# Layer norms of a last stage: weights centred once, squares summed on ScalarE, scale and residual in one instruction

### What does this kernel compute?

```python
def _layernorm(x, axis=-1, eps=1e-05):
    m = jnp.mean(x, axis=axis, keepdims=True)
    v = jnp.var(x, axis=axis, keepdims=True)
    return (x - m) / jnp.sqrt(v + eps)
...
        kvt = jnp.cumsum(k * v, axis=-2) * denom
        vhat = q * kvt
        return jnp.einsum('bse,fe->bsf', vhat, Wo)
...
        w = weight * scale_weight[:, None]
        out = jnp.einsum('bsi,oi->bso', x, w) + bias
...
    x = x + _layernorm(_L1_attn_ref(_layernorm(x, axis=-1), L1_attn_Wq, L1_attn_Wk, L1_attn_Wv, L1_attn_Wo), axis=-1)
    x = x + _layernorm(_L1_ffn_ref(_layernorm(x, axis=-1), L1_ffn_weight, L1_ffn_scale_weight, L1_ffn_bias), axis=-1)
```

### Which lines change?

Since a layer norm subtracts the mean over the 256 outputs, the columns of the output weights, of the second weights and of the bias are centred once, during the expert stage (`centre`); both products then have mean zero in every row. ScalarE squares their rows and adds the squares up into one number per row (`sum_squares`), and VectorE turns these into the variance plus eps (`scales`). One `scalar_tensor_tensor` scales a tile of a product and adds the residual. The norm in between, of the sum with the residual, keeps `bn_stats`.

```diff
+            def centre():
...
+                dve.tensor_reduce(means[:, 0:2 * DC], wof, AX.X, ALU.add).then_inc(centre_step, 1)
+                dve.tensor_reduce(means[:, 2 * DC:2 * DC + 1], bias, AX.X, ALU.add).then_inc(centre_step, 1)
+                dve.wait_ge(centre_step, 2)
+                dve.tensor_scalar(means, means, 1.0 / D, None, ALU.mult).then_inc(centre_step, 1)
+                dve.wait_ge(centre_step, 3)
+                dve.tensor_tensor(wof, wof, means[:, 0:2 * DC].unsqueeze(2).to_broadcast([P, 2 * DC, D]), ALU.subtract)\
+                    .then_inc(centred, 1)
+                dve.tensor_tensor(bias, bias, means[:, 2 * DC:2 * DC + 1].to_broadcast([P, D]), ALU.subtract)\
+                    .then_inc(centred, 1)
...
             for n in range(EARLY, LATE - 1):
                 hidden(n, n % 2)
+                if n == EARLY + 2:
+                    centre()
...
-            def o_stats(b):
-
-                k = done[2]
-                for x in range(NJ):
-                    if x % 2 == 0:
-                        dve.wait_ge(o_done, 2 * b + x // 2 + 1)
-                    step(dve.bn_stats(lnst[:, x], pair(mflat[x // 2])[:, x % 2]))
-                for x in range(NJ):
-                    dve.wait_ge(ln_step, done[0] - 3)
-                    step(dve.bn_aggr(lnm[:, k + x], lnst[:, x]))
-                dve.wait_ge(ln_step, done[0])
-                dve.tensor_scalar(lnv[:, k:k + 4], lnm[:, k:k + 4, 1], EPS, None, ALU.add).then_inc(ln_var, 1)
...
+            def scales(ready, count, k, b, kind):
+
+                dve.wait_ge(ready, count)
+                dve.tensor_scalar(lnv[:, k:k + NJ], sumsq[:, kind, b], 1.0 / D, EPS, ALU.mult, ALU.add).then_inc(ln_var, 1)
...
             def make_x3(b, stats):
...
                 for x in range(NJ):
-                    dve.tensor_scalar(lnout[:, m, x], pair(mflat[x // 2])[:, x % 2], lnm[:, k + x, 0:1],
-                                      lnr[:, k + x:k + x + 1], ALU.subtract, ALU.mult).then_inc(o_used, 1)
+                    dve.scalar_tensor_tensor(out=x3[:, m, x], in0=pair(mflat[x // 2])[:, x % 2], scalar=lnr[:, k + x:k + x + 1],
+                                             in1=x2n[:, m, x], op0=ALU.mult, op1=ALU.add).then_inc(o_used, 1)
                 dve.wait_ge(o_used, NJ * (b + 1))
-                dve.wait_ge(x2n_loaded[m], 16 * (b // 2 + 1))
-                dve.tensor_tensor(x3[:, m], lnout[:, m], x2n[:, m], ALU.add).then_inc(x3_ready, 1)
-                dve.wait_ge(x3_ready, b + 1)
                 return ln_stats(x3[:, m])
...
             def make_x4(b, stats):
...
-                ln_apply(lnout[:, m], lnout[:, m], stats)
-                dve.wait_ge(ln_step, done[0])
...
-                dve.tensor_tensor(x4[:, m], lnout[:, m], x3[:, m], ALU.add).then_inc(x4_ready, 1)
+                for x in range(NJ):
+                    ins = dve.scalar_tensor_tensor(out=x4[:, m, x], in0=fout[:, m, x], scalar=lnr[:, k + x:k + x + 1],
+                                                   in1=x3[:, m, x], op0=ALU.mult, op1=ALU.add)
+                ins.then_inc(x4_ready, 1)
...
             for b in range(B + 1):
                 if b < B:
-                    of_o = o_stats(b)
+                    of_o = scales(o_squared, 2 * b + 2, done[2], b, 0)
                 if b and b != B - 1:
 
-                    of_f = ffn_stats(b - 1)
+                    take_ffn(b - 1)
                 if b < B:
                     of_x3 = make_x3(b, of_o)
                 if b == B - 1:
-                    of_f = ffn_stats(b - 1)
+                    take_ffn(b - 1)
                 if b + 1 < B:
                     running_sums(b + 1, 0)
+                if b:
+                    of_f = scales(f_squared, 2 * b, done[2], b - 1, 1)
                 if b < B:
                     ln_apply(xn3[:, b % 2], x3[:, b % 2], of_x3, xn3_ready)
...
+            def sum_squares(kind, b, jj, rows, done):
+
+                for x in range(2):
+                    ins = act.activation(squares[:, kind, 2 * jj + x], rows[:, x], ACT.Square,
+                                         accum_out=sumsq[:, kind, b, 2 * jj + x:2 * jj + x + 1])
+                ins.then_inc(done, 1)
...
             for b in range(B):
+                o_squares(b)
+                if b:
+                    f_squares(b - 1)
                 if b + 1 < B:
                     keys(b + 1, 0)
                     keys(b + 1, 1)
...
+            f_squares(B - 1)
...
             pe.wait_ge(y_out, NT + JOBS)
+            pe.wait_ge(centred, 2)
```

More of the change, by code:

```diff
@@ L252, in sandwich @@
         vh = carve(2, DC, S)
-        lnout = carve(2, NJ, D)
+        fout = carve(2, NJ, D)
+        squares = carve(2, NJ, D)
         x4 = carve(2, NJ, D)
@@ L348, in sandwich @@
         o_used = sem("o_used")
-        x3_ready = sem("x3_ready")
+        centred = sem("centred")
+        centre_step = sem("centre_step")
+        o_squared = sem("o_squared")
+        f_squared = sem("f_squared")
         xn3_ready = sem("xn3_ready")
@@ L373, in sandwich @@
         ffn_banks = [work[3], flat[0]]
+        sumsq = sb("sumsq", [P, 2, B, NJ])[:]
+        means = sb("means", [P, 2 * DC + 1])[:]
         X2_FROM = 2
@@ L1109, in _ @@
             chain(dve.tensor_scalar(jobi.bitcast(mybir.dt.int32), jobe, float(E - 1), None, ALU.min))
+            def centre():
+                last = Body(H - 1)
+                for w in (3, 4):
+                    dve.wait_ge(freed[last.BANK["lt", w]], last.turn(("lt", w)) + 1)
+                dve.wait_ge(bias_loaded, 16)
+                wof = wofT.rearrange("p w c d -> p (w c) d")
+                dve.tensor_reduce(means[:, 0:2 * DC], wof, AX.X, ALU.add).then_inc(centre_step, 1)
[7 more added lines that the diff above has]
+                    .then_inc(centred, 1)
             for n in range(3, EARLY):
@@ L1176, in pair @@
                 return bank[:, 0:2 * D].rearrange("p (x d) -> p x d", x=2)
-            def o_stats(b):
-                k = done[2]
-                for x in range(NJ):
-                    if x % 2 == 0:
-                        dve.wait_ge(o_done, 2 * b + x // 2 + 1)
-                    step(dve.bn_stats(lnst[:, x], pair(mflat[x // 2])[:, x % 2]))
-                for x in range(NJ):
-                    dve.wait_ge(ln_step, done[0] - 3)
-                    step(dve.bn_aggr(lnm[:, k + x], lnst[:, x]))
-                dve.wait_ge(ln_step, done[0])
-                dve.tensor_scalar(lnv[:, k:k + 4], lnm[:, k:k + 4, 1], EPS, None, ALU.add).then_inc(ln_var, 1)
+            def scales(ready, count, k, b, kind):
+                dve.wait_ge(ready, count)
+                dve.tensor_scalar(lnv[:, k:k + NJ], sumsq[:, kind, b], 1.0 / D, EPS, ALU.mult, ALU.add).then_inc(ln_var, 1)
                 done[1] += 1
-                done[2] += 4
+                done[2] += NJ
                 return k, done[1]
@@ L1197, in make_x3, with take_ffn @@
                 k, count = stats
+                dve.wait_ge(x2n_loaded[m], 16 * (b // 2 + 1))
                 dve.wait_ge(ln_rstd, count)
                 for x in range(NJ):
-                    dve.tensor_scalar(lnout[:, m, x], pair(mflat[x // 2])[:, x % 2], lnm[:, k + x, 0:1],
-                                      lnr[:, k + x:k + x + 1], ALU.subtract, ALU.mult).then_inc(o_used, 1)
+                    dve.scalar_tensor_tensor(out=x3[:, m, x], in0=pair(mflat[x // 2])[:, x % 2], scalar=lnr[:, k + x:k + x + 1],
+                                             in1=x2n[:, m, x], op0=ALU.mult, op1=ALU.add).then_inc(o_used, 1)
                 dve.wait_ge(o_used, NJ * (b + 1))
-                dve.wait_ge(x2n_loaded[m], 16 * (b // 2 + 1))
-                dve.tensor_tensor(x3[:, m], lnout[:, m], x2n[:, m], ALU.add).then_inc(x3_ready, 1)
-                dve.wait_ge(x3_ready, b + 1)
                 return ln_stats(x3[:, m])
-            def ffn_stats(b):
+            def take_ffn(b):
                 m = b % 2
@@ L1213, in ffn_stats @@
                     if b == 0:
-                        dve.wait_ge(bias_loaded, 16)
-                    dve.tensor_tensor(lnout[:, m, 2 * jj:2 * jj + 2], pair(ffn_banks[jj]),
+                        dve.wait_ge(centred, 2)
+                    dve.tensor_tensor(fout[:, m, 2 * jj:2 * jj + 2], pair(ffn_banks[jj]),
                                       bias.unsqueeze(1).to_broadcast([P, 2, D]), ALU.add).then_inc(f_used, 1)
-                dve.wait_ge(f_used, 2 * b + 2)
-                return ln_stats(lnout[:, m])
             def make_x4(b, stats):
                 m = b % 2
-                ln_apply(lnout[:, m], lnout[:, m], stats)
-                dve.wait_ge(ln_step, done[0])
+                k, count = stats
+                dve.wait_ge(ln_rstd, count)
                 if b >= 2:
                     dve.wait_ge(x4_stored[m], 16 * (b // 2))
-                dve.tensor_tensor(x4[:, m], lnout[:, m], x3[:, m], ALU.add).then_inc(x4_ready, 1)
+                for x in range(NJ):
```

(13 more changed lines are left out.)

### What did one profiled run look like?

One profiled execution on the slowest core, in us unless ns is written; L12 is line 12 of the kernel. 1 busy time (PEld: TensorE's weight loads), 2 busy tenths in 40 slices (PEclk: granted clock), 3 DMA queues, 4 the chain that ended last, 5 costly groups with the idle time before them and its releaser, 6 DMA issues.

```text
span 1202.8 us, 21673 instructions
## 1 busy us (share of the span) xinstructions
PE 1136.4 (94%) x7828; PEld 833.7 (69%) x7828; DVE 765.1 (64%) x2120; ACT 598.5 (50%) x1432; POOL 235.8 (20%) x271
## 2 busy tenths in 40 slices
PE   5989999999999999999999999999879999997984
PEld 3677786877878778787787877877546666563543
DVE  4776677877768777686777867784501111494786
ACT  5656656556576565755756657565323333331110
POOL 4212111121122221122212122110310001350111
PEclk9989999999999999999999999999989999998997
DMA  9000000000000000000000000035711110121012
GB/s 310 15 1 15 14 1 19 1 19 19 2 18 2 19 18 2 19 1 19 19 2 19 2 19 6 1 111 184 279 54 44 49 44 32 52 79 53 1 36 70
DMA packets 44231, 50.17 MB, mean 42 GB/s; under 512 B 3448, under 2 KB 39936, under 8 KB 44000
## 3 DMA queue, kind: packets, MB, share of 16 engines
q1 hardware_dynamic: 41488, 41.57, 10.7%
q0 software_dynamic: 2640, 7.21, 1.8%
HBM read 36.45 MB, written 12.32 MB: 41 GB/s over the span
## 4 chain that ended last, share of the span: by engine, by line
PE 87%; DVE 8%; issue 2%; POOL 1%; ACT 1%; DMA 1%; POOLq 0%; DVEq 0%; ACTq 0%
PE work L1667 19%; PE work L1973 10%; PE work L1761 10%; PE work L1685 10%; PE readp L1776 9%; PE memp L1798 6%; PE memp L1992 5%; PE work L1711 3%; PE work L1737 3%; PE work L1697 3%; PE work L1749 2%; PE memp L2178 1%; PE memp L1984 1%; PE work L1721 1%; DVE lnst L938 1%
## 5 line engine op out<-in xcount | busy, mean ns | idle before, releaser
L551 POOL TENSOR_TENSOR arena<-arena,ones_s 128x512 f32<-128x512 f32 x128 | 135.4, 1063 | 621.8 <-ACT arena L1296 429.3
L1667 PE MATMUL work<-arena,wqkv 128*128 128x512 f32 x512 | 240.9, 603 | 0.7 <-ACT arena L1269 0.7
L1317 ACT ACTIVATE arena<-readp,rden 64x128 f32<-64x128 f32 x448 | 162.0, 362 | 68.7 <-DVE rden L720 62.6
L1667 PEld LDWEIGHTS work<-arena,wqkv 128*128 128x128 f32 x512 | 90.0, 191 | 81.5 <-issue 76.6
L1973 PE MATMUL work<-arena 128*128 (+1 forms) x312 | 140.5, 592 | 0.6 <-issue 0.6
L726 DVE SCALAR_TENSOR_TENSOR delta<-readp,rden,arena 64x128 f32<-64x128 f32 x384 | 134.5, 350 | 9.6
L1296 ACT COPY arena<-work 128x512 f32<-128x512 f32 x128 | 74.7, 583 | 124.4 <-PE work L1667 124.0
L793 DVE SCALAR_TENSOR_TENSOR arena<-arena 128x512 f32<-128x512 f32 (+1 forms) x192 | 90.8, 508 | 62.4 <-POOL arena L551 38.4
L968 DVE TENSOR_TENSOR arena<-arena,work 128x512 f32<-128x512 f32 x39 | 26.8, 687 | 162.8 <-ACT arena L1489 162.8
L1776 PEld LDWEIGHTS readp<-mem,arena 128*128 128x128 f32 x896 | 113.0, 192 | 24.3 <-issue 23.2
L1685 PE MATMUL work<-wqkv,arena 128*128 128x128 f32 x1024 | 127.8, 278 | 0.0
(11 more groups left out here) (182 smaller groups left out, 1542.1 us busy)
## 6 DMA issues: line engine op xcount, KB each, us to landing
arena<-in_L_ffn_w_gate_up_dram SPq DMA_DIRECT2D x8, 1024.0 KB, 14.3
arena<-in_L_ffn_w_down_dram SPq DMA_DIRECT2D x8, 512.0 KB, 12.3
arena<-rows_by_expert SPq DMA_DIRECT2D x23, 128.0 KB, 2.0
outputs_by_expert<-arena POOLq DMA_DIRECT2D x23, 128.0 KB, 2.0
arena<-in_L_attn_x_dram SPq DMA_DIRECT2D x4, 512.0 KB, 5.5
wqkv<-in_L_attn_Wq_dram SPq DMA_DIRECT2D x16, 128.0 KB, 2.5
wqkv<-in_L_attn_Wk_dram SPq DMA_DIRECT2D x16, 128.0 KB, 2.5
wqkv<-in_L_attn_Wv_dram SPq DMA_DIRECT2D x16, 128.0 KB, 2.6
```

Source lines behind the costliest of these rows:

```text
L551: pool.tensor_tensor(plus1[:, qk], raw[:, qk, g], ones_s[:].to_broadcast([P, S]), ALU.add).then_inc(plus1_done[c], 1)
L1317: ins = act.activation(fromm[own(r + p), g % 2, jj + r], readp[r][o, p, 0:DK], ACT.Copy, scale=rden[o, i % 2, b:b + 1])
L1667: ins = pe.matmul(w[:], wqkv[:, m, qk, x], xT[:, x, g], start=(x == 0), stop=(x == DC - 1))
```

### How fast was the old version?

| | before |
|---|---|
| time, median of 3 runs | 1204.02 us (1202.7 to 1204.91) |
| profiled execution: its own time | 1204.57 us |
| profiled execution: span | 1202.8 us |
| TensorE matmul busy | 1136.4 us (94%) |
| VectorE busy | 765.1 us (64%) |
| ScalarE busy | 598.5 us (50%) |
| GpSimd busy | 235.8 us (20%) |
| granted TensorE clock, mean | 0.981 of full speed |

### Faster or slower?

Run time went down by 1.1%.

| | before | after |
|---|---|---|
| time, median | 1203.94 us (1202.7 to 1204.91) | 1191.34 us (1190.46 to 1192.36) |
| ratio, 95% interval | | 0.9892 (0.9878 to 0.9906) |
| profiled execution: own time, span | 1204.57, 1202.8 us | 1190.61, 1188.9 us |

The account below looks back on a forecast made before the run. VectorE's norms and TensorE were taken to nearly tie in the last stage, with TensorE's 20.4 us the period afterwards. Periods 5.7 us plus tail 4.0 us gave 9.7 us saved: 1194.3 us, range 1189.5 to 1198.5.

Parts of the forecast that it names:

- VectorE's path sets the period, and TensorE will after the change: Last stage: TensorE waits for VectorE's running sums behind its norms; VectorE falls to about 13 us, then TensorE sets the period.
- VectorE's work: Last stage, per period: VectorE loses 3.4 + 1.9 + 1.1 = 6.4 us and falls to about 13 us.
- The first norm's fused step: Last stage, each batch's first norm: one pass estimated at 1.5 us replaces 3.4 us of scaling and residual.
- TensorE's floor at 20.4 us, so 2.6 us a period: Last stage, two periods of 23 us: TensorE's 20.4 us then sets the period, so each gains about 2.6 us.
- nearly tie: Last stage, full periods: VectorE works 18.90 and 20.04 us, TensorE 20.41 us, both idle waiting for each other.
- a little more: Last stage, periods: slightly over 5.7 us gained if TensorE's clock, 0.93 in one of them, stays full; no size given.
- The first period half a microsecond: Last stage, first period: with no second product to take, it gains only about half a microsecond.
- The tail 4.0 us: End of the last stage: VectorE alone on the path; first norm, last statistics and fused step together save 4.0 us.
- The last statistics: Tail, behind the second product: two squares on ScalarE, estimated at 0.8 us, replace 1.7 us of statistics.
- the last fused step: Tail, behind the second product: scaling and residual as one pass save 1.1 us.
- The centring costs nothing: Expert stage: some 3 us of VectorE falls into a gap between hidden tiles; nothing expected from it.
- The way to a slower kernel: ScalarE's squares about 2 us longer than statistics at each product, centring delaying one expert tile 3 us: about 1208 us; slower 0.02.

### Why was the prediction right in its sign, and where its terms were off?

Forecast were 1194.3 us (1189.5 to 1198.5) and a faster kernel; measured were 1191.34 us. The main cause of the outcome is that VectorE's norms no longer set the period of the last stage: it fell from 22.84 and 23.03 us to 18.65 us twice, where TensorE is busy for 18.32 us. That is 8.57 of the 12.67 us that the stage lost. VectorE's shorter path gave 5.34 of them (2.67 twice, from 21.32 us, the period of the old norms with TensorE at full clock, to 18.65), and the output products' return to full clock 3.23. The first period gave 1.62 and the tail 2.48. Forecast were 9.7 us in all: the two periods came out 3.4 us above their term and the first period 1.1, the tail 1.5 below; that the tail's miss took back a part of the others is luck.

- **VectorE's path sets the period, and TensorE will after the change (right).** With only the fused step, and statistics on VectorE, the kernel took 1195.47 us and its periods 19.84; with only the squares on ScalarE it took 1197.24 us, and its period 19.24 at full clock. Either half leaves VectorE the limit. Their savings, 1.48 and 2.08 us against the old path at full clock (21.32 us), add up to 3.56; TensorE's floor cuts that to 2.67. VectorE's work did fall by 5.9 us in one period (18.93 to 13.05) and 4.9 in the other (16.51 to 11.60), against 6.4 forecast, but a part of it, such as the second norm's scaling, had stood in a wait for TensorE and was worth nothing. The first norm's fused step was to save 1.9 us and saved 1.46: the four instructions of 537 ns that it replaces overlap and took 1.90 us together, and the fused step took 1.67 us and not 1.5.
- **TensorE's floor at 20.4 us, so 2.6 us a period (mis-sized).** This is the term that failed. The 20.4 us counted an output product at a lowered clock, and in the other stretch a piece of the next period; with that product at full clock the same instructions take 18.32 us. Nor did the two engines nearly tie: at full clock the old norms needed 21.32 us a period. Each period gained 4.19 and 4.38 us. The clock's part, called "a little more", is 1.52 + 1.71 = 3.23 us: with a filler product in TensorE's wait, and the norms left as they were, the kernel before went from 1204.04 to 1200.27 us, its output products of batches 1 and 2 from 5.20 and 5.38 us to 3.72, and its periods to 21.32 us.
- **The first period half a microsecond (too small).** It gave 1.62 us; with the fused step alone it already gave 1.42.
- **The tail 4.0 us (too large).** It gave 2.48. The premise that VectorE is alone on the path there failed: TensorE's transposes and second product of the last batch stand on it too, from 1186.58 to 1193.00 us in the kernel before. From the last output product to the transposes of the last batch the change saved 1.42 us (14.98 to 13.56) and not 2. Behind the squares and GpSimd's power, the wait for the last residual rows cost 0.79 us; loading them early took out that wait but only 0.44 us of the tail, and the kernel stayed at 1191.10 us. The second product then gave up 0.61 us: its first half took 3.50 us where it had taken 2.89, as the granted clock over the product was 0.71 against 0.80; why it was lower stays open. The last statistics saved 0.78 us and the last fused step 0.98, near the 0.9 and 1.1 forecast.
- **The centring costs nothing (right).** It took 3.3 us of a gap of 5.14, and the next tile came 5.83 us behind the last, as before.
- **The way to a slower kernel** asked ScalarE to be 2 us later than the statistics. Behind the output product the last two squares with their reads took 0.85 us, against 0.76 + 0.29 us of statistics. The 1208 us given for this way was not added up from terms.

The Trainium skill (TensorE: Matmul & The Clock Gate, What's actually happening) says that the array runs at a half or at the full rate, as recent activity decides. The trace agrees on the two rates: the output product of batch 2 of the kernel before had a granted 1.00 in its first 0.63 us, 0.50 (1.2 GHz) from 1149.40 to 1152.40 us, and 1.00 (2.4 GHz) at its end, and took 5.38 us where it takes 3.69 at full clock. The Trainium skill (TensorE: Matmul & The Clock Gate, Loop structure matters more than you think) has it that a copy out of PSUM on VectorE does not take the array off its full rate where the next matmuls follow immediately. Here they did not follow immediately: TensorE waited for VectorE's running sums, and two of the three output products that stood behind a wait of 1.96 or 1.97 us in the kernel before ran for a part at half rate.

### What carries over to other kernels?

Before TensorE's busy time is taken for a floor, its windows are cut at the loop's own marks and the granted clock is read beside them: here 20.4 us of busy time became 18.3 with not one instruction less. Two savings on the same path do not add up beyond the next engine's floor, and what stood in a wait is worth nothing. An idle time that the profile puts down to a load is priced against the next thing that the engine would have waited for: of 1.98 us, 1.19 stayed.

### What did the runs show of the hardware that was not expected?

- Twenty output products in six kernels stood behind waits of 0.20 to 1.53 us and all took 3.69 to 3.72 us. Of four behind waits of 1.96 or 1.97 us three took 5.20 to 5.38 us. Why the fourth, that of batch 3 in the kernel before, had the full clock stays open. The wait is also not all that differs: in the kernel before the eight transposes ahead of these products stood behind a wait of their own, of 0.46 or 0.62 us, so that the last wait alone costs the clock is not shown.
- The clock can fall inside a product and not only ahead of it: that of batch 2 in the kernel before ran at a granted 1.00 from 1148.57 to 1149.20 us and at 0.50 from 1149.40.
- An accumulated square on ScalarE is two instructions: 381 ns for 128x256 from PSUM, and 199 ns for reading the sum.
- Four fused steps of 128x256 took as long with one operand in PSUM (476 ns each) as with all in SBUF (480), where the `tensor_scalar` that they replace took 537 from PSUM and about 408 from SBUF.
